# A recommendation model on one core: the gather queue of GpSimd waits for a bank's rows before it goes far into the next bank

**Profiler page.** The page is one execution under the profiler, slowest core; times in us unless marked ns, Lnnn a source line. Parts: engine busy times, 40 slices in busy tenths (PEclk is TensorE's granted clock), DMA queues, the critical chain, the costliest instruction groups (busy, mean ns, idle before and its releaser), DMA issues.

```text
span 192.9 us, 2606 instructions
## 1 busy us (share of the span) xinstructions
PE 172.7 (90%) x948; PEld 140.0 (73%) x948; DVE 92.0 (48%) x187; ACT 79.9 (41%) x158; POOL 107.8 (56%) x108
## 2 busy tenths in 40 slices
PE   2999869793599959978999999999999999999984
PEld 1334369582498838866898889898988988888953
DVE  1000583996395939748326265644425383221230
ACT  1535845643534963644327233632275161301111
POOL 2777887878787887777777777777750000000000
PEclk9999966999669999999999999999999999999999
DMA  4999999521211111212212112222110000000000
GB/s 106 314 411 390 413 411 389 204 54 52 50 48 44 31 48 48 54 44 54 54 53 55 48 51 54 57 55 49 46 56 3 0 2 0 3 0 0 0 0 4
DMA packets 5135, 18.13 MB, mean 94 GB/s; under 512 B 1889, under 2 KB 2145, under 8 KB 4482
## 3 DMA queue, kind: packets, MB, share of 16 engines
q1 hardware_dynamic: 1794, 11.13, 15.4%
q0 software_dynamic: 3328, 6.82, 12.8%
HBM read 17.95 MB, written 0.00 MB: 93 GB/s over the span
## 4 chain that ended last, share of the span: by engine, by line
PE 59%; POOL 27%; issue 8%; DMA 4%; DVE 1%; ACT 1%; ACTq 0%
PE acc L450 36%; POOL rows L323 27%; PE dots_ps L406 10%; PE turned L459 4%; PE turned L392 4%; PE acc L426 3%; DMA rows<-emb,row_index 3%; DMA cat_i<-cat 1%; PE dots_ps L468 1%; PE dots_ps L426 0%; ACT xt L565 0%; PE acc L381 0%; PE acc L379 0%; PE acc L380 0%; ACT partial L576 0%
## 5 line engine op out<-in xcount | busy, mean ns | idle before, releaser
L323 POOL DMA_INDIRECT rows<-emb,row_index x104 | 107.6, 1035 | 34.8 <-issue 30.2
L450 PE MATMUL acc<-w_lo,xt_hi 128*128 128x512 f32 (+1 forms) x104 | 38.5, 375 | 0.0
L406 PEld LDWEIGHTS dots_ps<-feats 128*128 128x128 f32 x256 | 34.4, 213 | 1.3 <-issue 0.6
L406 PE MATMUL dots_ps<-feats 128*128 128x108 f32 x256 | 34.9, 296 | 0.0
L392 PE MATMUL turned<-consts,rows 128*128 128x128 f32 x104 | 17.3, 285 | 13.2 <-DMA rows<-emb,row_index 13.2
L647 DVE COPY feats<-turned 128x256 f32<-128x256 f32 x16 | 9.8, 616 | 40.4 <-PE turned L392 40.4
L526 ACT COPY feats<-turned 128x512 f32<-128x512 f32 x16 | 17.1, 1068 | 27.8 <-PE turned L392 27.7
L392 PEld LDWEIGHTS turned<-consts,rows 128*128 128x128 f32 x104 | 12.6, 145 | 19.2 <-DMA rows<-emb,row_index 16.8
L450 PE MATMUL acc<-w_hi,xt_hi 128*128 128x512 f32 x56 | 22.9, 410 | 0.0
L450 PEld LDWEIGHTS acc<-w_lo,xt_hi 128*128 128x128 f32 x104 | 19.6, 189 | 3.0
L568 ACT ACTIVATE xt_hi<-turned 128x512 fp32r<-128x512 f32 x16 | 9.6, 600 | 28.6 <-PE turned L459 28.5
(11 more groups left out here) (59 smaller groups left out, 216.5 us busy)
## 6 DMA issues: line engine op xcount, KB each, us to landing
w_raw<-top_w SPq DMA_DIRECT2D x2, 2048.0 KB, 24.3
w_raw<-top_w SPq DMA_DIRECT2D x2, 1024.0 KB, 15.2
rows<-emb,row_index POOLq DMA_INDIRECT x104, 2.7
w_raw<-top_w SPq DMA_DIRECT2D x1, 1536.0 KB, 11.4
bias_top<-rest SPq DMA_DIRECT2D x1, 768.0 KB, 27.9
w_bottom<-bottom_w SPq DMA_DIRECT2D x1, 640.0 KB, 4.2
wb_raw<-top_w SPq DMA_DIRECT2D x1, 512.0 KB, 6.3
bias_all<-bias SPq DMA_DIRECT2D x1, 512.0 KB, 7.2
```

The lines of the kernel that those rows point to most:

```text
L323: pool.indirect_dma_start(rows[:, c % ROW_RING, :], None, emb, bass.IndirectOffsetOnAxis(ap=row_index[:, c:c + 1], axis=0),).then_inc(gath ...
L406: mm = pe.matmul(dots_ps[:, n % 2, x, 0:GROUP * NF], feats[:, k % 2, i, :, :].rearrange("p s f -> p (s f)"), feats[:, k % 2, i, :, 0:NF], ...
L450: op = pe.matmul(acc[:, n % 2, 0:width_of(b, g)], x, w, start=i == 0, stop=i == len(steps) - 1)
```

**Starting point.**

| what | value |
|---|---|
| median of 3 runs | 194.83 us (194.71 to 195.53) |
| the profiled execution | 194.72 us, span 192.9 us |
| TensorE (PE) busy | 172.7 us, 90% |
| GpSimd (POOL) busy | 107.8 us, 56%, nearly all in the 104 gathers |
| idle of GpSimd before its gathers, by "issue" | 30.2 us |
| idle of TensorE before the transposes, by the rows' DMA | 13.2 us |
| share of the chain that ended last | PE 59%, POOL 27%, issue 8%, DMA 4% |

**Computes.**

```python
x = jnp.pad(numerical, ((0, 0), (0, PAD_DENSE - NUM_DENSE)))
for w, bias in ((bw0, bb0), (bw1, bb1), (bw2, bb2)):
    x = jax.nn.relu(x @ w + bias)
bottom_out = x
emb_out = jax.vmap(lambda tab, idx: tab[idx], in_axes=(0, 1), out_axes=1)(emb_tables, cat_features)
feats = jnp.concatenate([bottom_out[:, None, :], emb_out], axis=1)
Z = jnp.einsum('bnd,bmd->bnm', feats, feats)
pair = Z[:, iu, ju]
x = jnp.concatenate([bottom_out, pair, jnp.zeros((b, TOP_PAD - TOP_IN), feats.dtype)], axis=1)
for i, (w, bias) in enumerate(tops):      # 480 -> 1024 -> 1024 -> 512 -> 256 -> 1
    x = x @ w + bias
    if i < len(tops) - 1:
        x = jax.nn.relu(x)
```

**Modification.** Before gather c, GpSimd now waits for a bank's semaphore if gather c - 3 was the last of that bank. So it issues two gathers of the next bank, and the third only when all rows of the bank have landed. The bank after the last has no such gather, so 31 waits are added. Nothing is taken away.

```diff
+LEAD = 3
...
             pool.wait_ge(index_step, 3)
+            last_gathers = [h * GATHERS + BANK_AT[i] + BANK_GATHERS[i] - 1 for h in range(HALVES) for i in range(BANKS)]
             for k in range(HALVES):
                 for j in range(BANKS):
                     for n in range(BANK_GATHERS[j]):
                         c = k * GATHERS + BANK_AT[j] + n
+                        if c - LEAD in last_gathers:
+                            there = last_gathers.index(c - LEAD)
+                            pool.wait_ge(gathered[there], 16 * BANK_GATHERS[there % BANKS])
                         if c >= ROW_RING:
```

**Forecast.** GpSimd's gather stream was taken to bound the kernel nearly to 145 us. Early waits of about 7.5 us less about 2 us gave 5.5 us of delay, so 194.8 us became 200.3 us, range 197.2 to 203.2 us.

**After the run.** Slower: a run takes 4.3% more time than it did.

The kernel became slower: 203.25 us median (202.04 to 204.06, 10 runs) against 194.77 us (193.57 to 196.34, 10 runs) for the kernel before. The ratio is 1.0427, 95% interval 1.0388 to 1.0467. The profiled execution took 202.87 us with a span of 201.0 us, 8.1 us more than the 192.9 us of before. The median lies 0.05 us above the upper end of the predicted range, 203.2 us.

The account below looks back on a forecast made before the run.

Parts of the forecast that it names:

- the cause and the path: While weights load, landing takes 6.3 us, so early waits hold GpSimd; the delayed gather stream moves TensorE's end.
- That the stream sets the end, with some 0.3 us of slack: GpSimd's gathers bound the kernel nearly to 145 us; TensorE's end sees all but 0.3 us of the stream's delay.
- That late waits are already met: Late in the kernel: rows land in 2.6 us, before the third gather at 3.74 us; waits cost next to nothing.
- That the first three waits cost 2.6 us each, about 7.5 us: Banks ending at gathers 3, 6 and 10, while weights load: each wait costs about 6.3 - 3.7 = 2.6 us.
- That 2 us come back: Early stretch: about 2 us off, for shorter landing with fewer gathers in flight and slow gathers partly falling into waits.
- The sum: About 7.5 us of early waits less about 2 us leaves 5.5 us; the end moves by about 5.5 us.
- two waits priced at next to nothing: Bank 3's wait overlaps the one before and should cost little; late waits are already met.
- That more idle time at a lower clock costs a little: At TensorE's end: a little more idle time at a lower clock gives back the 0.3 us of slack.
- The way to no slowdown: Early gathers' own backlog makes the 6.3 us; two in flight land within 3.7 us, staying at 194.8 us; within 0.5%: 0.08.

**Why the prediction was right in its direction and too small in its size.**

The main cause: beside the loading of the weights rows need 6 to 7 us from issue to landing, but from the issue of a bank's last gather to the gather that now waits pass only 3.75 us, or 5.25 us where two slow gathers stand between. The waits of the first three banks therefore stop the stream of gathers for 3.61 + 2.57 + 2.07 = 8.25 us, and the kernel ends 8.1 us later. With these three waits alone the kernel took 202.7 us; with only the 25 waits that follow the weights it took 194.87 us, against 194.8 us before. The prediction had the cause and the path right; its sum gave 5.5 us, and the term that was too small is the 7.5 us for the three waits.

- **That the stream sets the end, with some 0.3 us of slack.** Right, though none of the slack shows. The last gather starts 8.10 us later, the last banks' transposes 8.07 us later, and the span is 8.1 us longer. A single stop of 6.70 us, made by waiting for a weight transfer instead of rows, lengthened the span by 6.9 us.
- **That late waits are already met.** Right. With the DMA quiet rows land in 2.6 us at the median, less than 3.75 us; one late wait cost 0.54 us, the others nothing that the trace shows.
- **That the first three waits cost 2.6 us each, about 7.5 us.** Right in kind, but this is the step that failed in size. I used the median landing of the stretch, 6.3 us, for each wait. The gathers that end the three banks (3, 6 and 10) have rows of their own in the trace of the kernel before:

```profile
L323 POOL DMA_INDIRECT rows<-emb,row_index x1: 944/944/944, 7.8 to 7.8; - x1
DMA to landing us min/median/max: 7.5/7.5/7.5
L323 POOL DMA_INDIRECT rows<-emb,row_index x1: 944/944/944, 11.5 to 11.5; - x1
DMA to landing us min/median/max: 6.4/6.4/6.4
L323 POOL DMA_INDIRECT rows<-emb,row_index x1: 940/940/940, 16.5 to 16.5; - x1
DMA to landing us min/median/max: 6.3/6.3/6.3
```

These are gathers 3, 6 and 10 alone, and their landings sum to 20.2 us. From landing to the next gather's start another 0.25 us passes, which I left out (in the kernel after 7.81 + 7.09 = 14.90, start at 15.15). With both, the term is 20.2 + 3 x 0.25 - 3 x 3.75 = 9.7 us, 2.2 us more than mine.

- **That 2 us come back, because fewer gathers in flight land sooner and because slow gathers (up to 2.0 us instead of 0.94 us) fall into the waits.** Right in size; of the two reasons only the second shows. The stops came to 8.25 us instead of those 9.7 us, and GpSimd's time in all gathers fell by 0.7 us, from 107.6 to 106.9 us: 2.2 us together. The slow gathers did fall into a wait: gathers 10 and 11 took 1.82 and 1.58 us, so 5.25 us instead of 3.75 us passed before the third stop. That fewer gathers in flight land sooner is not shown: the three landings took 7.09, 6.04 and 7.07 us, again 20.2 us. The last of them holds gather 10's own long issue; without it the sum would be 19.3 us (an estimate, 1.82 - 0.94 us taken off), but gather 3 alone differs by 0.7 us between runs, as the last point says.
- **The sum.** Stops of 8.25 us, 0.58 us for two waits priced at next to nothing (0.04 us for bank 3, 0.54 us for one late bank), less 0.7 us of gather time, make the 8.1 us by which the stream ends later. The prediction had 7.5 - 2 = 5.5 us in their place. The medians of the runs differ by 8.5 us; the 0.4 us more is less than the spread of single runs of the kernel after (202.04 to 204.06 us).
- **That more idle time at a lower clock costs a little.** TensorE's mean granted clock was 0.949 against 0.964 and its busy time 173.7 us against 172.7 us, but nothing of it shows at the end: from the last banks' transposes on both kernels take 48.0 us.
- **The way to no slowdown, that landing is slow by the gathers' own backlog.** It fell. With the weight transfers held back until 19.02 us the same gathers met their waits, and the stops moved to the three banks that then ran beside the weights, 3.09 to 4.08 us each. A small effect of the backlog is not shown either: gather 3 took 7.0 to 7.7 us to land in the six traces that have the weights beside it, and among them 7.5 us in the kernel before and 7.1 us in the kernel with the late waits alone, whose early gathers are issued in the same way.

The Trainium skill, in "DMA: Bandwidth & Descriptors", section "Anatomy of one DMA — SWDGE (gpsimd) path", gives a fit of 2.0 us plus bytes over 436e3; for a gather of 64 KB that makes an estimate of 2.15 us. The traces of this case have 2.6 us with the DMA quiet, and 6.2 to 6.3 us beside the weights, so the fit can't be used for a wait that falls into a load. The same page of the Trainium skill, in its section "Rules for kernel authors", says to issue a DMA early and to wait on its semaphore late. The runs agree: moving each wait from two gathers after its bank to four brought the loss from 8.5 us to 1.6 us (196.37 against 194.8 us).

**What to carry to other kernels.**

Here a wait in a queue that issues DMAs cost the landing time, plus 0.25 us, less the time that the queue's own work in between took. Take the landing time from the stretch where the wait lies, since here 2.6 us turned into 6 to 7 us beside a bulk load, and from the row of the very transfer that is waited for: bank 0's took 7.5 us where the median of the stretch was 6.3 us. In this kernel the issuing engine ran without a pause and its last transfer fed the end with 0.3 us of slack, and every stop was paid in full at the end. A relief should be read from rows too: the slow gathers in the wait show, and the hoped-for shorter landing can't be told from the spread between runs.

**What the runs showed of the hardware that was not expected.**

- Issuing fewer gathers did not make them land measurably sooner beside the weights: the last gathers of the first three banks took 20.2 us in sum to land before and after, one of the three after a long issue of its own. The bulk transfers did come a little earlier: the 2,048 KB weight transfers took 22.8 us to land against 24.3 us. In the other two kernels that stop the early gathers for 6 us and more beside the weights they took 22.9 us, and with the early gathers as before, or with one stop of 1.7 us, 24.1 and 24.4 us.
- Some gathers take GpSimd 1.2 us and more instead of 0.94 us. In the traces before and after, each of them runs beside one of VectorE's subtractions on the weights (128 partitions by 1,024 floats, 1.2 us each). In the kernel before the subtractions start at 21.48 and 23.51 us, and gathers 14 and 15, at 21.49 and 23.80 us, take 2.00 and 1.74 us. After the change they start at 22.50 and 24.37 us, and gathers 10 and 11, at 22.70 and 24.83 us, take 1.82 and 1.58 us. In the kernel that waits once for a weight transfer they start at 25.72, 29.02 and 33.82 us, and the slow gathers move with them: those at 29.45 and 33.87 us take 1.61 and 1.98 us, those from 18.20 to 28.20 us 0.94 to 0.95 us. One of these, at 25.70 us, ran beside the first subtraction without being slow. That the subtractions are the cause was not tried by a run of its own.
